# Thirteen block buffers in one pool, with the low part written over the loaded block

### What does this kernel compute?

```python
def reference(x, adj, ...):                    # x 4096 x 128, adj 4096 x 4096, all float32
    x = _layernorm(x + L0(x, adj))             # product 0: relu(D^-1 (a*adj + (1-a)*I) x W^T + b)
    x = _layernorm(x + x @ W_self + (adj @ x / clip(adj.sum(1), 1)) @ W_neigh)   # product 1
    u, v = x, v_node_feats
    for _ in range(3):                         # products 2 to 6
        v = mlp_uv(adj @ u)
        u = mlp_vu(adj @ v)                    # not needed in the last round
    x = _layernorm(x + v)
    A_norm  = adj   / deg_rows                 # where deg > 0
    A_normT = adj.T / deg_columns
    return _layernorm(x + A_norm @ x @ W_in + A_normT @ x @ W_out)   # products 7 and 8
```

### What was edited?

The three separate sets of buffers (3 + 5 + 5) become one pool of 13, of the same size in total. The plan gives each loaded block a buffer of the pool, and each high part another one; the low part is written over the loaded block. A load, and a high part, waits until TensorE is done with the block that last held its buffer (for a whole block, until it is added up too). In the plan a load goes out when two buffers are open and the block four loads ahead of it has been split. In product 0 a low part now follows the addition of its own block, since it overwrites it. The last two buffers lie where `acc` and `fold` are and stay closed until the degrees are done, as one pair did before.

```diff
--- before.py
+++ after.py
@@ -19,8 +19,9 @@
 GJ = 4
 NG = JT // GJ
 GW = GJ * CH
-RING = 3
-HALF = 5
+BUFS = 13
+AHEAD = 4
+SPARE = 2
 BANKS = 3
 EPS = 1e-5
 SLOPE = 0.01
@@ -128,10 +129,9 @@
         self.at = {}
         self.t = 0
         self.free = dict.fromkeys(self.order, 0)
-        self.slot, self.earlier, self.slot_of = [None] * HALF, {}, {}
-        self.slot_free = [0] * HALF
-        self.landed, self.released, self.loads = {}, {}, 0
-        self.load_end = 0
+        self.holder = [None] * BUFS
+        self.raw_buf, self.hi_buf, self.before_raw, self.before_hi = {}, {}, {}, {}
+        self.load_end = self.loads = 0
         self.next_hi = self.next_acc = 0
         self.splits = [w.v for w in VISITS if w.split]
         self.next_lo = 0
@@ -163,11 +163,24 @@
 
 
 
+    def open_buffers(self):
+
+        out = []
+        for b, v in enumerate(self.holder):
+            if v is None and b >= BUFS - 2 and not self.ready((0, NCH - 1, "deg")):
+                continue
+            if v is None or self.ready(("gone", v)):
+                out.append((0 if v is None else self.at["gone", v], b))
+        return [b for _, b in sorted(out)]
+
     def load(self):
         while self.loads < NV:
             v = self.loads
-            if v >= RING and not self.ready(("raw", v - RING)):
+            free = self.open_buffers()
+            if len(free) < SPARE or v - AHEAD >= 0 and not self.ready(("raw", v - AHEAD)):
                 return
+            self.raw_buf[v], self.before_raw[v] = free[0], self.holder[free[0]]
+            self.holder[free[0]] = v
             self.load_end = max(self.t + self.LATENCY, self.load_end) + self.LOAD
             self.at["landed", v] = self.load_end
             self.loads += 1
@@ -316,7 +329,7 @@
             self.at["main", w.v] = end - self.SYNC
             if w.shared:
                 self.parts.append(w)
-        if turn.part or not w.shared:
+        if w.split and (turn.part or not w.shared):
             self.at["gone", w.v] = end + 1
         if turn.final:
             if turn.part:
@@ -352,20 +365,10 @@
         if self.next_hi < len(self.splits):
             v = self.splits[self.next_hi]
             if self.ready(("landed", v)):
-                best = None
-                for s in range(HALF):
-                    if s == HALF - 1 and not self.ready((0, NCH - 1, "deg")):
-                        continue
-                    holder = self.slot[s]
-                    if holder is not None and not self.ready(("gone", holder)):
-                        continue
-                    since = self.at["gone", holder] if holder is not None else 0
-                    if best is None or since < best[0]:
-                        best = (since, s)
-                if best:
-                    s = best[1]
-                    self.slot_of[v], self.earlier[v] = s, self.slot[s]
-                    self.slot[s] = v
+                free = self.open_buffers()
+                if free:
+                    self.hi_buf[v], self.before_hi[v] = free[0], self.holder[free[0]]
+                    self.holder[free[0]] = v
                     self.put("ACT", 14 if VISITS[v].p < 2 else self.HI, ("hi", v), ("hi", v))
                     self.next_hi += 1
 
@@ -385,7 +388,7 @@
             return
         v = self.next_acc
         w = VISITS[self.splits[self.next_lo]] if self.next_lo < len(self.splits) else None
-        if w and self.ready(("hi", w.v)) and (v >= NCH * NG or w.v <= v):
+        if w and self.ready(("hi", w.v)) and w.v < max(v, NCH * NG * (v >= NCH * NG) and NV):
             self.put("DVE", self.LO, ("lo", w.v), ("lo", w.v))
             self.next_lo += 1
             return
@@ -403,15 +406,15 @@
                 self.next_acc += 1
 
     def release(self):
-        for v in range(max(0, self.loads - RING), self.loads):
-            if ("raw", v) in self.at:
+
+        for v in range(max(0, self.loads - BUFS), self.loads):
+            w = VISITS[v]
+            if ("raw", v) in self.at or (("lo", v) if w.split else ("pe_raw", v)) not in self.at:
                 continue
-            w = VISITS[v]
-            if w.p == 0 and ("acc", v) not in self.at:
-                continue
-            if w.split and ("lo", v) not in self.at or not w.split and ("pe_raw", v) not in self.at:
-                continue
-            self.at["raw", v] = max([self.at["lo", v] if w.split else self.at["pe_raw", v]] + ([self.at["acc", v]] if w.p == 0 else []))
+            if w.split:
+                self.at["raw", v] = self.at["lo", v]
+            elif ("acc", v) in self.at:
+                self.at["raw", v] = self.at["gone", v] = max(self.at["pe_raw", v], self.at["acc", v])
 
     def run(self):
         while self.first_open() < len(CHUNKS):
@@ -427,7 +430,9 @@
 
 PLAN = Plan()
 TURNS = PLAN.turns
-SLOT, EARLIER = PLAN.slot_of, PLAN.earlier
+RAW, HI = PLAN.raw_buf, PLAN.hi_buf
+
+LOADED = {v: sum(RAW[i] == RAW[v] for i in range(v + 1)) for v in RAW}
 
 SPLITS = {v: i for i, v in enumerate(PLAN.splits)}
 
@@ -465,14 +470,14 @@
         def sem(name):
             return ctx.enter_context(nc.semaphore(name))
 
-        raw = sb("raw", [P, RING, GW])
-        a_hi = sb("a_hi", [P, HALF, GW], F32R)
-        a_hi_end = nc.sbuf_base
-        a_lo = sb("a_lo", [P, HALF, GW], F32R)
-        a_lo_end = nc.sbuf_base
-
-        acc = nc.alloc_sbuf_tensor_at("acc", [P, GW], F32, offset=a_hi_end - 4 * GW)
-        fold = nc.alloc_sbuf_tensor_at("fold", [P, GW // 2], F32, offset=a_lo_end - 4 * GW)
+
+
+        pool = sb("pool", [P, BUFS, GW], F32R)
+        pool_end = nc.sbuf_base
+        land = nc.alloc_sbuf_tensor_at("land", [P, BUFS, GW], F32, offset=pool_end - 4 * BUFS * GW)
+
+        acc = nc.alloc_sbuf_tensor_at("acc", [P, GW], F32, offset=pool_end - 4 * GW)
+        fold = nc.alloc_sbuf_tensor_at("fold", [P, GW // 2], F32, offset=pool_end - 8 * GW)
 
         x_res = sb("x_res", [P, JT * P])
         x_hi = [sb(f"x_hi{i}", [P, JT * P], F32R) for i in range(2)]
@@ -511,7 +516,7 @@
         xt_landed = [sem(f"xt_landed{i}") for i in range(2)]
         alpha_in = sem("alpha_in")
         consts_in = sem("consts_in")
-        raw_in = [sem(f"raw_in{i}") for i in range(RING)]
+        raw_in = [sem(f"raw_in{i}") for i in range(BUFS)]
         act_groups = sem("act_groups")
         lo_done = sem("lo_done")
         pe_turns = sem("pe_turns")
@@ -577,7 +582,20 @@
             return ps_h3 if (q, row) == EARLY else ps_main[ORDER[q, row] % BANKS]
 
         def wait_landed(eng, v):
-            eng.wait_ge(raw_in[v % RING], 16 * (v // RING + 1))
+            eng.wait_ge(raw_in[RAW[v]], 16 * LOADED[v])
+
+        def loaded(v):
+            return land[:, RAW[v], :]
+
+        def wait_free(eng, before, buf):
+
+            if before is None:
+                if buf >= BUFS - 2:
+                    eng.wait_ge(deg_done, NCH)
+                return
+            if not VISITS[before].split:
+                eng.wait_ge(acc_step, acc_count(before))
+            eng.wait_ge(pe_turns, GONE[before])
 
         def wait_rows_free(eng, e):
 
@@ -592,18 +610,11 @@
         def _(sp):
             for vis in VISITS:
                 v = vis.v
-                if v >= RING:
-                    before = VISITS[v - RING]
-                    if before.p == 0:
-                        sp.wait_ge(acc_step, acc_count(before.v))
-                    if before.split:
-                        sp.wait_ge(lo_done, SPLITS[before.v] + 1)
-                    else:
-                        sp.wait_ge(pe_turns, GONE[before.v])
+                wait_free(sp, PLAN.before_raw[v], RAW[v])
                 if v < NG:
                     sp.dma_start(chunk(x_res, v), chunk(x, v)).then_inc(x_landed[v], 16)
                 blocks = a_blocks if vis.p == NPROD - 1 else at_blocks
-                sp.dma_start(raw[:, v % RING, :], blocks[vis.row, vis.g]).then_inc(raw_in[v % RING], 16)
+                sp.dma_start(land[:, RAW[v], :], blocks[vis.row, vis.g]).then_inc(raw_in[RAW[v]], 16)
                 if vis.p == 0 and v % NG == 2:
                     row = vis.row
                     if row >= 2:
@@ -614,21 +625,17 @@
         def _(act):
             def group(vis):
                 v = vis.v
-                loaded = raw[:, v % RING, :]
                 wait_landed(act, v)
-                if EARLIER[v] is not None:
-                    act.wait_ge(pe_turns, GONE[EARLIER[v]])
-                elif SLOT[v] == HALF - 1:
-                    act.wait_ge(deg_done, NCH)
+                wait_free(act, PLAN.before_hi[v], HI[v])
                 if vis.p < 2:
                     for j in range(GJ):
                         own = slice(j * CH, (j + 1) * CH)
                         jt = JT * vis.row + GJ * vis.g + j
-                        last = nc.scalar.activation(a_hi[:, SLOT[v], own], loaded[:, own], ACT.Copy,
+                        last = nc.scalar.activation(pool[:, HI[v], own], loaded(v)[:, own], ACT.Copy,
```

(18 more changed lines are left out.)

### What did one profiled run look like?

How to read it: one execution, slowest core, us unless ns; L and a number is a source line. 1 busy time by engine, 2 the same in 40 slices (tenths; PEclk the granted TensorE clock), 3 DMA queues, 4 the chain that set the end, 5 groups by cost and what they waited for, 6 DMA issues and landing times.

```text
span 1838.3 us, 19118 instructions
## 1 busy us (share of the span) xinstructions
PE 1773.4 (96%) x7664; PEld 1384.5 (75%) x7664; DVE 1197.7 (65%) x1218; ACT 877.0 (48%) x1072; POOL 0.2 (0%) x4
## 2 busy tenths in 40 slices
PE   6999999999999999999999999999999999998987
PEld 2466788788878887888778887888788887776765
DVE  3898998956554546444645445453886567788876
ACT  0132345655464436444555445444554446555544
POOL 0000000000000000000000000000000000000000
PEclk9999999999999999999999999999999999999999
DMA  7776655555565657464746555564756658988885
GB/s 283 282 284 234 223 201 210 204 204 206 192 237 189 223 189 269 144 228 166 260 170 229 206 191 218 186 229 183 272 185 230 227 215 332 334 310 301 336 292 189
DMA packets 66954, 425.80 MB, mean 232 GB/s; under 512 B 7985, under 2 KB 13873, under 8 KB 15921
## 3 DMA queue, kind: packets, MB, share of 16 engines
q1 hardware_dynamic: 59616, 421.55, 62.6%
q10 hardware_dynamic: 7248, 3.02, 0.6%
HBM read 422.45 MB, written 2.10 MB: 231 GB/s over the span
## 4 chain that ended last, share of the span: by engine, by line
PE 78%; DVE 9%; DMA 8%; ACT 3%; issue 1%; ACTq 1%; SPq 0%; DVEq 0%
PE ps_main L913 13%; PE ps_main L915 13%; PE ps_main L914 13%; PE ps_part L914 9%; PE ps_part L915 9%; PE ps_part L913 8%; DVE a_lo L903 5%; PE ps_main L919 4%; DMA raw<-in_at 4%; DMA raw<-in_a 4%; PE ps_rows L924 3%; ACT a_hi L631 3%; PE ps_h L961 2%; PE ps_h L966 1%; ACTq L687 1%
## 5 line engine op out<-in xcount | busy, mean ns | idle before, releaser
L903 DVE TENSOR_TENSOR a_lo<-raw,a_hi 128x2048 fp32r<-128x2048 f32 x362 | 827.1, 2288 | 457.6 <-ACT a_hi L631 415.5
L631 ACT CAST a_hi<-raw 128x2048 fp32r<-128x2048 f32 x298 | 569.2, 1910 | 508.8 <-PE ps_part L915 265.9
L913 PE MATMUL ps_main<-a_hi,x_hi 128*128 128x512 f32 x1416 | 580.2, 410 | 37.2 <-DVE a_lo L903 30.1
L915 PE MATMUL ps_main<-a_hi,x_lo 128*128 128x512 f32 x1416 | 554.5, 392 | 0.0
L914 PE MATMUL ps_main<-a_lo,x_hi 128*128 128x512 f32 x1416 | 554.4, 392 | 0.0
L913 PEld LDWEIGHTS ps_main<-a_hi,x_hi 128*128 128x128 f32 x1416 | 267.3, 189 | 120.1 <-DVE a_lo L903 43.0
L914 PEld LDWEIGHTS ps_main<-a_lo,x_hi 128*128 128x128 f32 x1416 | 267.4, 189 | 60.7 <-issue 9.6
L915 PEld LDWEIGHTS ps_main<-a_hi,x_lo 128*128 128x128 f32 x1416 | 267.0, 189 | 56.8
L913 PE MATMUL ps_part<-a_hi,x_hi 128*128 128x512 f32 x712 | 294.0, 413 | 0.0
L914 PE MATMUL ps_part<-a_lo,x_hi 128*128 128x512 f32 x712 | 277.5, 390 | 0.0
L915 PE MATMUL ps_part<-a_hi,x_lo 128*128 128x512 f32 x712 | 277.5, 390 | 0.0
(11 more groups left out here) (94 smaller groups left out, 734.1 us busy)
## 6 DMA issues: line engine op xcount, KB each, us to landing
raw<-in_at SPq DMA_DIRECT2D x334, 1024.0 KB, 4.9
raw<-in_a SPq DMA_DIRECT2D x64, 1024.0 KB, 5.3
x_res<-in_x SPq DMA_DIRECT2D x8, 256.0 KB, 5.7
out<-h ACTq DMA_DIRECT2D x8, 256.0 KB, 5.0
agg<-in_xt SPq DMA_DIRECT2D x4, 256.0 KB, 5.1
h<-in_xt SPq DMA_DIRECT2D x4, 256.0 KB, 5.1
w_uv_W<-in_uv_W ACTq DMA_DIRECT2D x3, 64.0 KB, 11.7
w_vu_W<-in_vu_W ACTq DMA_DIRECT2D x3, 64.0 KB, 10.8
```

The source lines that it names most:

```text
L631: nc.scalar.copy(a_hi[:, SLOT[v], :], loaded).then_inc(act_groups, 1)
L903: nc.vector.tensor_tensor(a_lo[:, SLOT[v], :], raw[:, v % RING, :], a_hi[:, SLOT[v], :].bitcast(F32), ALU.subtract).then_inc(lo_done, 1)
L913: nc.tensor.matmul(bank[:, :], tile(hi, jt), block_hi, start=t.first and j == 0, stop=False)
L915: return nc.tensor.matmul(bank[:, :], tile(lo, jt), block_hi, start=False, stop=t.final and j == GJ - 1)
```

### How long did it take before?

| what | value |
|---|---|
| time, median of 3 runs | 1845.54 us (1838.55 to 1848.58) |
| the profiled execution: its time, its span | 1840.07 us, 1838.3 us |
| TensorE (PE) busy | 1773.4 us, 96% |
| VectorE (DVE) busy | 1197.7 us, 65% |
| ScalarE (ACT) busy | 877.0 us, 48% |
| moved by DMA | 425.80 MB, mean 232 GB/s |
| longest wait of VectorE: low part on high part | 415.5 us |
| longest wait of ScalarE: high part on TensorE's second turns | 265.9 us |
| highest rate in one of the page's 40 slices | 336 GB/s |

### What was expected?

It took TensorE's waiting at the start and in the last products, there on the ring of three buffers, to bound the kernel: 1845.5 - 15 (last stretch) - 1 (stretch before) - 5 (start) = 1824 us, range 1807 to 1840.

### Faster or slower?

Faster: a run takes 1.5% less time than it did.

| | before | after |
|---|---|---|
| median | 1847.06 us (4 runs) | 1817.67 us (1815.29 to 1821.43, 4 runs) |
| ratio to before | | 0.9848, interval 0.9807 to 0.989 |
| span of the profiled execution | 1838.3 us | 1813.5 us |

The kernel became 29 us faster by the medians and 25 us by the spans. Where that comes from is seen with four marks that both traces have: the end of the VectorE step that takes TensorE's sum for the first rows of product 0, the last rows of product 6, the first rows of product 8 and its last rows (times in us from the start of the span, worked out from the traces).

The account below looks back on a forecast made before the run.

Parts of the forecast that it names:

- The main cause: Last products: three loaded-block buffers, each held 9.12 us through load and splitting, give one block in 3.04 us at best.
- The gain at the end: Last products: 15 us saved from 1620 to 1800 us, and 1 or 2 more in the nearly full stretch before.
- The first stretch: The stretch just before 1620 us: nearly full, so it may give 1 or 2 us more.
- the second stretch: 1620 to 1800 us: 681 matmuls worth 155 us at 0.228, 25 us lost; 180 becomes about 165.
- the prediction's figure for TensorE: 1620 to 1800 us: 155 us of TensorE work, from 681 matmuls at 0.228 us each.
- 336 GB/s: 1620 to 1800 us: 55 MB of transfers take 164 us at this rate, that of the page's best slice.
- The start: First 46 us, TensorE busy 31: eleven buffers can be filled before anything is released; 5 us gained.
- The way to the other side: First product: low parts 2.3 us later for 28 split blocks starve TensorE; a quarter exposed, 16 us, 1856 us; slower 0.07.
- The next limit: 1620 to 1800 us after the change: VectorE's 145 us, TensorE's 155, transfers 164, so about 165.

### Why was the prediction right, and which of its terms were not?

**The main cause.** In the last two products each block is used once, and the kernel before let a load start only when the block three loads ahead had been split. Load, high part and low part (4.90, 1.92 and 2.30 us in one turn) went round in three buffers, so a block came every 3.04 us at best, while TensorE needs 2.74. In the changed kernel a load waits for TensorE to be done with an older block, so the three times overlap. That wait is nearly all of the gain: with the rule of the ring of three put back for the last 96 loads, and nothing else, the kernel took 1847.7 us (1.001 of before, 0.9992 to 1.0028), and 1817.67 without. The last two products took 336.5 us before, 303.1 after and 333.5 with the rule put back, so 30.4 of their 33.4 us hang on that wait. The prediction named this cause.

**The pool itself was not needed.** The kernel before, with its 13 buffers shared out as five loaded blocks and four pairs, took 1799.93 us (0.9747 of before), without a pool and without writing in place. And in the changed kernel a ring of four for the last loads gave 1819.84 us, close to the full gain. There a load took 6.6 us (median; 5.1 with the ring of three), so four slots give a block every 2.7 us or so (an estimate), just enough for TensorE's 2.74.

**The gain at the end was forecast as 16 us; it was 33.** This is the term that was mis-sized. The two traces can be lined up by how many of the blocks' matmuls, those with 512 columns, are still to come. The work that took the kernel before from 1500 to 1620 us then took 112.1 us instead of 120 (forecast: 1 us saved), that from 1620 to 1800 us took 155.3 instead of 180 (forecast: 15 us saved), and the rest, for which nothing was forecast, 2.3 us less. Three readings made the forecast too small.

The first stretch was taken as nearly full, since TensorE was busy 116 of 120 us. But a matmul is recorded as 0.39 us long while one starts every 0.23, so a busy share hides many short stalls; the number of matmuls, 524 before and 554 after, does not.

In the second stretch all 681 matmuls were taken at 0.228 us, 155 us of work and 25 us lost. But 72 of them have 128 columns, and eight such take 0.89 us, 0.11 each:

```profile
L924 PE MATMUL ps_rows<-w_W_out,agg 128*128 128x128 f32 x48 | 6.3, 274 | 0.0
L924 PE MATMUL ps_rows<-w_W_in,agg 128*128 128x128 f32 x24 | 3.2, 274 | 0.0
```
```profile
1611.16 0.89 PE ps_rows L924 x8
```

Counted by size the work is about 147 us and the loss about 33 (an estimate from these rows). With five loaded blocks the same work took 148.3 us. That the changed kernel took 155.3, just the prediction's figure for TensorE, is chance.

And that stretch was capped at 336 GB/s, the best slice of the profile's page of the kernel before. That was what a ring of three had called for, not what the transfers could carry: after the change the stretch from 1620 to 1780 us ran at 349 GB/s, and with five loaded blocks at 363.

**The start was forecast as a gain of 5 us; it was a loss of 6.7 in the first rows, nearly all of which lasts to the end.** The step that failed was that more loads at once could only help. Eleven loads sent from 1 to 21 us held up the constants that ScalarE sends meanwhile: it was done at 23.8 us instead of 16.2, VectorE's first addition came 7.6 us later for it, and the last constant landed later still. With the fifth load and those behind it held until ScalarE's first high part was made, at 20.6 us, the kernel took 1812.87 us; its first rows ended 6.0 us earlier, and the last ones 5.5 us earlier. The forecast of 1824 us against 1817.67 measured is therefore better than its terms, by luck: the end was 17 us too small and the start 12 us too good.

**The way to the other side did not happen.** The low parts that now follow their block's addition were to starve TensorE in product 0. TensorE's idle time from 60 to 320 us was 1.5 us before and nil after, by gaps of more than 0.3 us. Writing in place costs VectorE nothing: its low parts took 2288 ns before and 2287 after.

**The next limit.** From the fourth on, a row of product 8 now takes 24.3 us, against 26.3 to 30.5 before. TensorE's own work is 8 turns of 2.74 and 0.91 us of small matmuls, 22.8 us. With five loaded blocks the last four rows take 22.7 each. What makes up the rest in the changed kernel is read from the trace, not shown by a run: at each row's end ScalarE waits (5.48 us in the row looked at) for the moments, by the order that the plan gave it, before it makes the next high part.

### What carries over to other kernels?

Where a buffer goes round through load, conversion and use, add up the times it is held and divide by the number of buffers; if that is above the consumer's time per block, each block pays the difference, and more buffers in that ring can win it back. Here one more brought 27.7 of 30.4 us. Leave some room, since the load itself took longer with four in the ring (6.6 us instead of 5.1), and see whether another ring can give the buffers (here 5 and 4 instead of 3 and 5 beat a new scheme). Read lost time from the number of instructions in a stretch, each size at the rate of a full stretch, and do not take the highest transfer rate seen so far for the limit while the loads are gated. More loads at the start also compete with the small transfers that the first steps need: hold them until those are sent.

### What did the runs show of the hardware?

Large transfers on one queue held up small ones on another, both in sending and in landing: with eleven 1 MB loads sent from 1 to 21 us the two `rb_b` transfers took 3.37 us to send and 23.7 us (median) to land, against 1.25 and 4.4 us before, and `ident` 19.0 us against 9.3 to land. With the fifth load and those behind it held back, `rb_b` took 1.03 and 4.8 us. The Trainium skill, "DMA: Bandwidth & Descriptors", section "Queues, rings and completion order", says that a DMA engine takes turns between the queues at the granularity of packets. No run here shows those turns. What the traces show is that the small transfers waited long all the same, and that sending them slowed down as well.

The transfers ran at 363 GB/s over 160 us with five loaded blocks, and at 386 GB/s in one slice of 45 us of the changed kernel. The Trainium skill, "DMA: Bandwidth & Descriptors", section "Specifications", gives about 358 GB/s as the limit of a core to HBM, half of what it gives for a stack that two cores share. This kernel ran on one core, and the measurements are above that figure.

```profile
GB/s 353 310 194 287 169 193 231 231 161 190 206 233 185 179 195 272 125 226 210 201 221 202 201 202 294 134 215 186 249 211 213 209 229 330 386 335 342 364 352 166
```

This is the line of the changed kernel's page, 40 slices of 45 us; in the last products it reads 330, 386, 335, 342, 364 and 352, where the kernel before had 332, 334, 310, 301, 336 and 292.
